# A compare on VectorE gets its lane numbers from PSUM, in the gated stage of a four-stage graph network

**Profiler page.** One profiled execution on the slowest core, in us unless ns is written; L12 is line 12 of the kernel. 1 busy time (PEld: TensorE's weight loads), 2 busy tenths in 40 slices (PEclk: granted clock), 3 DMA queues, 4 the chain that ended last, 5 costly groups with the idle time before them and its releaser, 6 DMA issues. The chain is left out here.

```text
span 3283.5 us, 45208 instructions
## 1 busy us (share of the span) xinstructions
PE 3106.7 (95%) x14568; PEld 2006.1 (61%) x14568; DVE 1370.8 (42%) x3096; ACT 1408.2 (43%) x2506; POOL 846.8 (26%) x939
## 2 busy tenths in 40 slices
PE   7879999979999998999999799999999999999998
PEld 6865555547788775777777555555555555555554
DVE  7971110125666667999999511111111111111112
ACT  6860000225555555888888423333332222222333
POOL 2010000037777763777777000000000000000000
PEclk8989999989999998999999899999999999999999
DMA  2556667723333323666666467666677766777774
GB/s 90 231 236 243 273 282 286 286 61 83 87 83 83 83 70 92 186 194 184 186 185 183 181 288 288 283 284 281 284 287 290 290 281 281 290 291 298 290 298 169
DMA packets 166699, 709.29 MB, mean 216 GB/s; under 512 B 39287, under 2 KB 133090, under 8 KB 153423
## 3 DMA queue, kind: packets, MB, share of 16 engines
q1 hardware_dynamic: 127865, 618.84, 48.5%
q0 software_dynamic: 33600, 83.09, 9.1%
q10 hardware_dynamic: 5011, 4.48, 0.5%
HBM read 657.91 MB, written 48.07 MB: 215 GB/s over the span
## 5 line engine op out<-in xcount | busy, mean ns | idle before, releaser
L1422 PE MATMUL deep_out_psum<-deep_adjacency,deep_scaled_nodes_odd 125*128 125x450 f32 (+1 forms) x1750 | 669.7, 537 | 0.0
L1422 PE MATMUL deep_out_psum<-deep_adjacency,deep_scaled_nodes 125*128 125x450 f32 (+1 forms) x1750 | 669.7, 537 | 0.0
L1670 POOL DMA_INDIRECT source_rows<-gat_source_rows,pair_src x416 | 396.5, 953 | 575.3 <-POOLq L64 448.8
L1422 PEld LDWEIGHTS deep_out_psum<-deep_adjacency,deep_scaled_nodes_odd 125*128 125x128 f32 x1750 | 328.4, 189 | 299.8 <-issue 298.9
L1422 PEld LDWEIGHTS deep_out_psum<-deep_adjacency,deep_scaled_nodes 125*128 125x128 f32 x1750 | 328.1, 189 | 298.9 <-issue 298.0
L2100 POOL DMA_INDIRECT near_room<-gate_source_rows,pair_src x416 | 395.1, 950 | 141.7 <-issue 119.2
L1480 ACT ACTIVATE deep_squares_high<-deep_aggregate,deep_vectors 128x450 fp32r<-128x450 f32 (+1 forms) x70 | 46.7, 668 | 618.1 <-DVE deep_aggregate L1552 618.1
L1422 PE MATMUL gcn_out_psum<-adjacency_columns,gcn_scaled_nodes 125*128 125x450 f32 (+1 forms) x700 | 268.7, 538 | 0.0
L2198 PE MATMUL gate_banks<-edge_weights,edge_features_t 128*128 128x256 f32 x832 | 248.4, 380 | 0.0
L1566 DVE SCALAR_TENSOR_TENSOR deep_normed<-deep_aggregate,deep_vectors,deep_squares 128x450 f32<-128x450 f32 (+1 forms) x70 | 47.9, 684 | 384.9 <-ACT deep_squares L1489 384.9
L1422 PEld LDWEIGHTS gcn_out_psum<-adjacency_columns,gcn_scaled_nodes 125*128 125x128 f32 x700 | 131.2, 190 | 123.5 <-issue 122.8
(11 more groups left out here) (418 smaller groups left out, 4754.0 us busy)
## 6 DMA issues: line engine op xcount, KB each, us to landing
deep_adjacency<-adjacency SPq DMA_DIRECT2D x69, 5625.0 KB, 16.2
adjacency_columns<-adjacency SPq DMA_DIRECT2D x19, 5625.0 KB, 16.1
adjacency<-adjacency_columns SPq DMA_DIRECT2D x7, 5625.0 KB, 17.7
edge_features<-in_edge_attr_dram SPq DMA_DIRECT2D x416, 64.0 KB
att_node_rows<-pair_dst_rows SPq DMA_DIRECT2D x104, 128.0 KB
gate_node_rows<-pair_dst_rows SPq DMA_DIRECT2D x104, 128.0 KB, 3.3
source_rows<-gat_source_rows,pair_src POOLq DMA_INDIRECT x416, 2.5
near_room<-gate_source_rows,pair_src POOLq DMA_INDIRECT x416
```

Source lines behind the costliest of these rows:

```text
L1422: m = nc.tensor.matmul(op[:, n % 2, 0:cols], h[l % 2][:, s, :], ring[0:T, n % 2, s, 0:cols], start=s == 0, stop=s == NS - 1)
L1670: pool.indirect_dma_start(xj[:, b % HOLD, q, :], None, d["h_r"], bass.IndirectOffsetOnAxis(ap=c["pair_src"][:, b * PQ + q:b * PQ + q + 1], ...
```

**Starting point.**

| what | before |
|---|---|
| median of 3 runs | 3285.12 us |
| profiled execution, its own time | 3285.47 us |
| span of its profile | 3283.5 us |
| granted TensorE clock, mean | 0.977 |
| first and last start of the `oht` compare (L2364) | 1287.2 and 1819.2 us |
| busy in 1600 to 1700 us: TensorE, VectorE, ScalarE, GpSimd | 92.83, 95.56, 82.63, 75.62 us |
| VectorE's addition of gathered rows (L2377), two starts in a row | 1604.14 and 1609.14 us |
| its wait for TensorE ahead of the merge (L2399), 1400 to 1800 us | 17.0 us in 80 blocks |

**Reference program.**

```python
def _L2_gnn_ref(x, edge_index, edge_attr, W_f, b_f, W_s, b_s):
    src, dst = (edge_index[0], edge_index[1])          # 50,000 edges
    z = jnp.concatenate([x[dst], x[src], edge_attr], axis=-1)
    gate = jax.nn.sigmoid(z @ W_f + b_f)
    core = jax.nn.softplus(z @ W_s + b_s)
    msg = gate * core
    agg = jax.ops.segment_sum(msg, dst, num_segments=x.shape[0])
    return x + agg
```

**Change tried.** The compare that makes `oht` turns from an operation on one tensor with a scalar for each partition into one on two tensors. The second tensor is a column of lane numbers in PSUM, broadcast over 512 columns. The column takes the room of one of the three blocks' places, so the places for `oh` are copied to PSUM for two blocks at a time.

```diff
--- before.py
+++ after.py
@@ -2054,7 +2054,8 @@
         p_tgt = [p_src[1], p_src[0]]
         stage = [out[:, 0, :, :], out[:, 1, :, :], ab[0:T, :, :], sp_[0:T, :, :]]
         p_e, p_a = banks[:, 0, :], banks[:, 1, :]
-        places = banks[:, 1, PQ * T:PQ * T + 3 * PQ]
+        places = banks[:, 1, PQ * T:PQ * T + 2 * PQ]
+        lane = banks[0:T, 1, PQ * T + 2 * PQ:PQ * T + 2 * PQ + 1]
         p_z = banks[:, 2:8, :].rearrange("p (k a) c -> p k a c", k=CORES)
 
         def core_of(b):
@@ -2352,7 +2353,7 @@
                 vec.tensor_tensor(rows[:, 2, s0:s0 + n, :], full[:, g % 3, 0:n, :], rows[:, 1, s0:s0 + n, :], ALU.subtract).then_inc(s_p2, 1)
 
             def copy_places(b):
-                n = min(3, NPB - b) * PQ
+                n = 2 * PQ
                 if b:
                     dve.wait_ge(s_oh, b)
                 vec.tensor_copy(places[:, 0:n], c["pair_dst"][:, b * PQ:b * PQ + n]).then_inc(s_pl, 1)
@@ -2361,11 +2362,11 @@
                 dve.wait_ge(s_dr[b % 4], 16 * (b // 4 + 1))
                 if b >= 2:
                     dve.wait_ge(s_z, b - 1)
-                vec.tensor_scalar(oht[:, b % 2, :], dr[0:T, b % 4, :], c["lane"][0:T, 0:1], None, ALU.is_equal).then_inc(s_oht, 1)
+                dve.wait_ge(s_pl, b // 2 + 2)
+                vec.tensor_tensor(oht[:, b % 2, :], dr[0:T, b % 4, :], lane.to_broadcast([T, PQ * 128]), ALU.is_equal).then_inc(s_oht, 1)
                 if b >= 4:
                     dve.wait_ge(s_A, b - 3)
-                dve.wait_ge(s_pl, b // 3 + 1)
-                place = places[:, b % 3 * PQ:(b % 3 + 1) * PQ]
+                place = places[:, b % 2 * PQ:(b % 2 + 1) * PQ]
                 vec.tensor_tensor(oh[:, b % 4, :, :], c["ramp"][:, 0:T].unsqueeze(1).to_broadcast([128, PQ, T]),
                                   place.unsqueeze(2).to_broadcast([128, PQ, T]), ALU.is_equal).then_inc(s_oh, 1)
 
@@ -2426,9 +2427,12 @@
                     dve.wait_ge(s_w, 32)
                     vec.tensor_scalar(we[:, 0:D], we[:, 0:D], -1.0, None, ALU.mult).then_inc(s_wn, 1)
                 if i == 7:
+                    vec.tensor_copy(lane, c["lane"][0:T, 0:1]).then_inc(s_pl, 1)
                     copy_places(0)
                 if i in (7, 8):
                     onehots(i - 7)
+                if i == 8:
+                    copy_places(2)
             for g in range(NG_ + 1):
                 if there(g):
                     rest(g)
@@ -2450,7 +2454,7 @@
                     merge(b - 1)
                 if 1 <= b < NPB - 1:
                     fold(b - 1)
-                if b % 3 == 0 and b + 3 < NPB:
+                if b % 2 and b + 3 < NPB:
                     copy_places(b + 3)
             message(NPB - 1)
             fold(NPB - 2)
```

**Predicted.** VectorE and GpSimd were taken as tied at 5.00 us a block, VectorE then limiting at 5.17. Compare (+0.15) and copies (+0.04, partly paid) gave about +0.17 us, over some 102 blocks +17.5 us: 3302.5 us, range 3296 to 3308.

**After the run.** Change in run time: +0.65%.

The changed kernel takes 3306.48 us, the median of 4 runs (3305.16 to 3307.44), against 3284.78 us (3283.87 to 3285.15) for the kernel before in the same comparison. The ratio is 1.0065, with a 95% interval of 1.0052 to 1.0077: slower by 21.7 us. The prediction was 3302.5 us.

A forecast was written before the change was run, and what follows sets the result against it.

The forecast's parts named there:

- The direction and its reason: Compare for the transposed one-hot: slower by over 0.2% (chance 0.87); old compare waits for GpSimd up to 0.19 us a block.
- The new limit: Steady blocks of the gated stage: VectorE's chain becomes the limit with 5.17 us a block against GpSimd's 5.00.
- The compare's term: Transposed one-hot's compare on VectorE: 0.60 us start to start instead of 0.45, so +0.15 us a block.
- The copies' term: Copy of places on VectorE, every second block instead of every third: +0.04 us mean, part paid by the shorter wait.
- The other side: New compare keeps about 0.35 us despite PSUM; GpSimd's 5.00 us holds the stage, about 3284 us; within 0.2%: chance 0.09.

**Why the prediction was right, and 4 us short.**

**Main cause.** The compare for the transposed one-hot costs more as an operation on two tensors: over the 104 blocks of the gated stage it took 49.9 us before and 70.6 us after, 20.7 of the 21.7 us measured (3284.78 to 3306.48 us). With this form alone put into the kernel before, lane numbers still in SBUF, the kernel took 3306.07 us against 3286.15 us in the same comparison.

**The direction and its reason held.** The prediction said that the old compare, able to take 338 ns, waited for GpSimd's gather instruction up to 0.19 us a block. With the gathers left out from the fifth block on, it took 348 ns in the median and 351 at most, and the kernel took 3271.65 us. In the kernel before, 82 of 104 compares lasted 0.45 to 0.55 us and ended 0.10 to 0.13 us after a gather instruction. The wait was real, and its removal is worth about 14 us; but the fast form that it went with was worth more. Without gathers in either, the changed kernel took 3307.57 us, 35.9 us more than the old one. VectorE adds the gathered rows once a block, and the time from the first to the last of these additions gives the period: the slow form and its copies cost (536.0 - 500.9) / 103 = 0.34 us a block, of which the removed wait gave back (514.2 - 500.9) / 103 = 0.13 us.

**The new limit held.** VectorE was forecast to become the only limit, with 5.17 us a block against GpSimd's 5.00. It is 5.19 us (77 blocks in 400 us, 80 before), GpSimd's waits for VectorE rose from 4.6 to 30.7 us in those 400 us, and leaving out the gathers moved the changed kernel's stage by 0.4 us only (535.6 to 536.0 us).

**The compare's term was too small.** The prediction took the new compare right (0.67 us forecast, 0.68 measured) and the old one wrong: 0.45 us from start to start, out of one block whose compare lasted 0.53 us, near the median of 527 ns. The mean over all blocks was 480 ns, because the compare is shorter whenever something else has made VectorE late: 0.45 to 0.49 us in most blocks with a copy of the places ahead of it. The first ten blocks of the stage had no such wait at all, with 0.34 or 0.35 us, so that the change cost them the full difference of 0.33 us; the prediction took one price for all blocks. 679 - 480 = 199 ns a block is +20.7 us over 104 blocks, where 0.15 us over 102 blocks had given 15.3 us.

**The copies' term was too large.** For copying the places every second block instead of every third, the prediction gave 0.04 us a block, on the ground that the old copies had been hidden in the wait. It took part of this off again, as paid by the shorter wait, so that 0.02 us a block, about 2 us, stood in its sum of 0.17. What was hidden already stands in the compare's mean; on top of that come only 17 more copies at 0.07 us, 1.2 us. In the kernel before, where the wait is still there, copying for two blocks cost nothing: the additions spanned 514.0 us against 514.2, and the kernel took 3285.20 us against 3286.15 us.

**The other side did not come.** The prediction's strongest way to an unchanged time was that the new compare keeps a fast rate of about 0.35 us. The two-tensor form takes 679 ns with the second operand in PSUM and 684 ns with it in SBUF, both near the 655 ns of the other one-hot's compare of 500 columns, from which the term had been read. The Trainium skill, VectorE: DVE Perf Modes, in "The perf-mode tier table", has a one-tensor operation on bf16 in SBUF at four times the base rate, and a two-tensor one at the base rate when its operands are 32-bit or one of them lies in PSUM. The runs agree on which is faster; the whole instructions stand at 348 ns for the old form, without gathers, and 679 ns for the new one here, a factor of two and not of four.

**What to carry to other kernels.**

An instruction that waits for a shared resource can still be cheaper, wait included, than the form that never waits: compare the mean of the waiting form over all its executions with the duration of the other form. A wait that varies also absorbs small work placed ahead of it, and it can be absent in the first blocks, so price a change by means or sums over the stage, not by the median block (480 ns in the mean here, 527 in the median). Before removing such a wait, look at what paces the other engine: here the gathers' rhythm of 1.25 us already makes about 5.00 us a block, so that even a faster compare could have gained next to nothing while they stayed (argued from the rhythm, not run).

**What the runs showed of the hardware.**

The wait between VectorE and a GpSimd gather has a direction that depends on the form. The one-tensor compare, bf16 in SBUF, is the one that waits: in 82 of 104 blocks it lasts 0.45 to 0.55 us and ends 0.10 to 0.13 us after the gather's end, while the gathers keep their 1.25 us rhythm. It is held only by a gather's later part: four compares that started 0.07 to 0.27 us after a gather's start took 0.34 or 0.35 us, as without gathers. The two-tensor compare with both operands in SBUF never waits (684 ns, 681 to 687). In most blocks it overlaps only the last 0.12 us or less of an earlier gather, but six start with 0.33 to 0.86 us of a gather left and are no longer. Here it is the gather that waits: of the 96 that start while such a compare runs, 95 end 0.80 to 0.84 us after the compare's end. Most of them take 1.08 to 1.18 us instead of 0.94, and the mean of the gathers from 1400 to 1800 us goes from 946 to 996 ns. With the second operand in PSUM neither is stretched (679 and 945 ns).

The Trainium skill, SBUF — State Buffer, in "Who interferes with whom", says that one-tensor operations in a two-port mode contend with GpSimd, that two-tensor operations with both inputs in SBUF contend with a GpSimd instruction that reads SBUF, and that an operation with at most one SBUF input, outside the two-port modes, does not. The three cases above agree. It also says that whichever of the two comes second is blocked for the whole of the other's instruction. Here the old compare ended 0.11 us after the gather although it takes 0.35 us alone, it was not held when it started within 0.27 us of the gather's start, and the two-tensor compares that came second were not held at all. For this kernel the measured times decide.
